# Handing one-hot chunks from VectorE to TensorE in pieces of up to eight

### Which function is being tuned?

```python
h_neigh = feat @ W_neigh
h_sparse = _maxk(h_neigh, 32)
msg = h_sparse[src]                                   # 200000 edges
summed = jax.ops.segment_sum(msg, dst, num_segments=n)
deg = jax.ops.segment_sum(jnp.ones((src.shape[0],)), dst, num_segments=n)
neigh = summed / jnp.maximum(deg, 1.0)[:, None]
return h_self + neigh
```

### What does the change do?

VectorE raised a semaphore once per chunk and asked once per chunk whether its slot was free; TensorE waited once and signalled once per chunk. Now the chunks of a unit are cut into pieces of at most eight. VectorE waits once for all slots of a piece, writes its one-hots and signals once; TensorE waits once, does all matmuls of the piece and signals once. The 16 slots stay. A wait for a slot is now a wait for the whole piece that last held it.

```diff
+    PIECE = COUNT_HOT // 2
...
+    Piece = namedtuple("Piece", "number at chunks closes")
+    PIECES = []
+    for unit in UNITS:
+        for offset in range(0, unit.chunks, PIECE):
+            held = min(PIECE, unit.chunks - offset)
+            PIECES.append(Piece(len(PIECES), unit.at + offset, held, unit.last and offset + held == unit.chunks))
+    PIECES_OF = [[piece for piece in PIECES if unit.at <= piece.at < unit.at + unit.chunks] for unit in UNITS]
...
-                    act.wait_ge(s_hot, UNITS[unit.number - STAGED].at + UNITS[unit.number - STAGED].chunks)
+                    act.wait_ge(s_hot, PIECES_OF[unit.number - STAGED][-1].number + 1)
...
-                for c in range(unit.at, unit.at + unit.chunks):
-                    lo, key = hot_slot(c)
-                    pe.wait_ge(s_hot, c + 1)
-                    m = pe.matmul(out, lo, key, start=(c == WINDOW_AT[unit.window]), stop=(c + 1 == WINDOW_AT[unit.window + 1]))
-                    m.then_inc(s_counts if c + 1 == WINDOW_AT[unit.window + 1] else s_hot_free, 1)
+                for piece in PIECES_OF[unit.number]:
+                    pe.wait_ge(s_hot, piece.number + 1)
+                    for c in range(piece.at, piece.at + piece.chunks):
+                        lo, key = hot_slot(c)
+                        m = pe.matmul(out, lo, key, start=(c == WINDOW_AT[unit.window]), stop=(c + 1 == WINDOW_AT[unit.window + 1]))
+                    m.then_inc(s_counts if piece.closes else s_hot_free, 1)
...
-                for u in range(unit.chunks):
-                    c, at = unit.at + u, unit.number % STAGED
-                    lo, key = hot_slot(c)
-                    if c >= COUNT_HOT:
-                        free(c - COUNT_HOT)
-                    dve.tensor_scalar(lo, iota[:, 0:T], lo_staged[:, at, u:u + 1], None, ALU.is_equal)
-                    dve.tensor_scalar(key, iota[:, 0:KEYS], key_staged[:, at, u:u + 1], None, ALU.is_equal).then_inc(s_hot, 1)
+                for piece in PIECES_OF[unit.number]:
+                    if piece.at + piece.chunks > COUNT_HOT:
+                        free(piece.at + piece.chunks - 1 - COUNT_HOT)
+                    for c in range(piece.at, piece.at + piece.chunks):
+                        at, u = unit.number % STAGED, c - unit.at
+                        lo, key = hot_slot(c)
+                        dve.tensor_scalar(lo, iota[:, 0:T], lo_staged[:, at, u:u + 1], None, ALU.is_equal)
+                        last = dve.tensor_scalar(key, iota[:, 0:KEYS], key_staged[:, at, u:u + 1], None, ALU.is_equal)
+                    last.then_inc(s_hot, 1)
...
-                closed = sum(c >= end - 1 for end in WINDOW_AT[1:])
-                if c + 1 in WINDOW_AT:
+                held = next(piece for piece in PIECES if piece.at <= c < piece.at + piece.chunks)
+                closed = sum(piece.closes for piece in PIECES[:held.number + 1])
+                if held.closes:
                     dve.wait_ge(s_counts, closed)
                 else:
-                    dve.wait_ge(s_hot_free, c + 1 - closed)
+                    dve.wait_ge(s_hot_free, held.number + 1 - closed)
```

### Where does the old version spend its time?

One profiled execution on the slowest core, in us unless ns is written; L12 is line 12 of the kernel. 1 busy time (PEld: TensorE's weight loads), 2 busy tenths in 40 slices (PEclk: granted clock), 3 DMA queues, 4 the chain that ended last, 5 costly groups with the idle time before them and its releaser, 6 DMA issues.

```text
span 1880.7 us, 29660 instructions
## 1 busy us (share of the span) xinstructions
PE 1453.8 (77%) x6995; PEld 925.5 (49%) x6995; DVE 1296.1 (69%) x4748; ACT 292.7 (16%) x764; POOL 1160.1 (62%) x1260
## 2 busy tenths in 40 slices
PE   2698645376777698798798888989888888429998
PEld 1354344243444363465454645545455546325666
DVE  5999992276777659869769698686969596751111
ACT  1354321000000001111111111111111120002211
POOL 3255564677777777777777777675766574325122
PEclk9799866577778689999799998999999888659999
DMA  9122139333434343444344534343434443314000
GB/s 218 41 83 71 60 99 220 89 104 110 113 112 126 112 131 110 124 128 121 114 128 123 144 110 137 109 126 101 127 111 116 123 116 92 93 27 117 17 23 25
DMA packets 128351, 199.87 MB, mean 106 GB/s; under 512 B 37335, under 2 KB 89382, under 8 KB 128249
## 3 DMA queue, kind: packets, MB, share of 16 engines
q0 software_dynamic: 53616, 131.54, 25.2%
q10 hardware_dynamic: 38636, 40.69, 7.3%
q1 hardware_dynamic: 35997, 26.43, 6.3%
HBM read 162.33 MB, written 35.71 MB: 105 GB/s over the span
## 4 chain that ended last, share of the span: by engine, by line
PE 32%; DVE 30%; POOL 15%; issue 14%; DVEq 4%; SPq 3%; DMA 2%; POOLq 0%; ACT 0%
POOL ring L722 15%; DVE region_k L1456 7%; DVE region_k L1457 7%; PE bank L1099 6%; PE bank L1146 5%; PE bank L1160 4%; PE bank L1039 2%; PE bank L1052 2%; PE bank L953 2%; PE bank L1025 2%; SPq L530 2%; DVEq L1440 2%; DVE region_r L1341 1%; PE bank L987 1%; DVE region_r L1337 1%
## 5 line engine op out<-in xcount | busy, mean ns | idle before, releaser
L722 POOL DMA_INDIRECT ring<-rows_d,stage x928 | 973.2, 1049 | 385.0 <-issue 267.7
L1052 PE MATMUL bank<-ring,region_v 128*125 x1084 | 353.7, 450 | 149.5 <-SPq L585 149.3
L1039 PE MATMUL bank<-region_k 128*125 128x500 f16 x978 | 360.6, 442 | 47.8 <-DVE region_k L1457 28.7
L1456 DVE TENSOR_SCALAR region_k<-iota,region_k 128x125 f16<-128x125 f16 x978 | 304.9, 312 | 132.3 <-PE bank L1039 123.0
L1457 DVE TENSOR_SCALAR region_k<-iota,region_k 128x500 f16<-128x500 f16 x978 | 361.2, 369 | 0.0
L1052 PEld LDWEIGHTS bank<-ring,region_v 128*125 x1084 | 162.2, 150 | 259.9 <-issue 191.4
L1039 PEld LDWEIGHTS bank<-region_k 128*125 128x125 f16 x978 | 141.4, 146 | 257.2 <-DVE region_k L1457 179.1
L1440 DVE SCALAR_TENSOR_TENSOR region_v<-iota,tile_start,dstT 128x500 f16 x271 | 198.2, 740 | 54.0 <-issue 22.4
L1053 PE MATMUL bank<-ones,region_v 128*125 128x2 f16 x1084 | 188.8, 174 | 0.0
L869 ACT ACTIVATE region_k<-bank 125x500 f16<-125x500 f32 (+1 forms) x117 | 67.7, 579 | 670.2 <-PE bank L1039 670.2
L1053 PEld LDWEIGHTS bank<-ones,region_v 128*125 x1084 | 165.7, 153 | 0.0
(11 more groups left out here) (307 smaller groups left out, 1992.2 us busy)
## 6 DMA issues: line engine op xcount, KB each, us to landing
ring<-rows_d,stage POOLq DMA_INDIRECT x928
kept_d<-region_v ACTq DMA_DIRECT2D x50, 252.0 KB
region_v<-xT_d ACTq DMA_DIRECT2D x53, 125.0 KB, 7.2
xT_d<-region_r ACTq DMA_DIRECT2D x51, 125.0 KB, 2.0
rows_d<-region_r SPq DMA_DIRECT2D x50, 125.0 KB
region_k<-in_x_dram ACTq DMA_DIRECT2D x50, 125.0 KB
out_dram<-region_v ACTq DMA_DIRECT2D x50, 125.0 KB
region_v<-in_x_dram SPq DMA_DIRECT2D x5, 1120.0 KB
```

The source lines that it names most:

```text
L722: pool.indirect_dma_start(out=ring[:, c, :], out_offset=None, in_=rows_d, in_offset=bass.IndirectOffsetOnAxis(ap=stage[:, c:c + 1], axis=0 ...
L1039: m = pe.matmul(out, lo, key, start=(c == WINDOW_AT[unit.window]), stop=(c + 1 == WINDOW_AT[unit.window + 1]))
L1052: m = pe.matmul(total, onehot_s, row_s, start=False, stop=False, skip_group_check=True)
L1456: dve.tensor_scalar(lo, iota[:, 0:T], lo_staged[:, at, u:u + 1], None, ALU.is_equal)
```

### How long did it take before?

| | |
|---|---|
| time, median of 3 runs | 1880.54 us (1878.36 to 1884.91) |
| the profiled execution's own time | 1882.49 us |
| its span in the profile | 1880.7 us |
| TensorE matmul busy | 1453.8 us (77%) |
| VectorE busy | 1296.1 us (69%) |
| GpSimd busy | 1160.1 us (62%) |
| ScalarE busy | 292.7 us (16%) |
| mean granted TensorE clock | 0.865 of full speed |

### What happened to the run time?

The kernel now needs 0.89% more time.

The kernel with the change takes 1899.49 us (median of 10 runs, 1891.57 to 1903.87), the kernel before took 1883.59 us beside it (10 runs, 1878.36 to 1885.67). The ratio is 1.0089, with a 95% interval of 1.0071 to 1.0106: slower by 15.9 us.

What follows compares the result with a forecast made beforehand. The prediction took VectorE and TensorE in turn to bound the counting. Late last pieces (9 us) and later returns (8 us) make 17 us; gathers absorb perhaps half, leaving 9 us: 1889 us, range 1872 to 1906 us.

Steps and rivals of the forecast that it cites:

- the handshakes themselves save nothing on VectorE: Between VectorE's one-hots in the counting: a signal and a wait cost next to nothing; steps 0.16 us without, 0.26 us with.
- the late start of the last piece: At the end of a position's units TensorE starts its last piece late: 0.3 to 0.5 us exposed, some 23 positions, about 9 us.
- the later return of a waiting VectorE: Where VectorE stands for full slots, 11 or so times, it resumes 1.3 us or more later; about 8 us reaches the end.
- the matmuls of a burst at 0.21 us each: TensorE's last piece in the counting: up to eight matmuls of 0.21 us left, 1.5 to 1.7 us, where it had one.
- what gathers absorb: Where GpSimd's gathers lead, they absorb perhaps half of the 17 us cost, leaving 9 us.
- The way to a faster time: Part of VectorE's 0.26 us step is handshake, say 0.03 us for each of 978 chunks: 1866 us; faster by over 0.3%: 0.16.

### Why was the prediction right on the time, and wrong on where it is lost?

**The main cause.** The change makes the kernel 15.9 us slower (1899.5 against 1883.6 us) because windows of 9 to 12 chunks are cut into a piece of 8 and a short rest, and slots are released by whole pieces. Then VectorE can't fill a piece before TensorE has finished the piece of 8 before it, and the two take turns instead of working side by side. In those positions VectorE's waits for TensorE in the counting grew from 2.9 us (one wait) to 29.3 us (eleven), and their stretch from 166.3 to 195.3 us. Cut into equal pieces, with nothing else changed, the kernel took 1879.3 us beside 1881.7 us of the kernel before; with the release put back to one per chunk and the late start of pieces kept, 1872.2 us; with pieces in the windows above 8 chunks alone, 1906.7 us.

**Right: the handshakes themselves save nothing on VectorE.** Its steps from one one-hot to the next are 0.16 and 0.26 us with and without a signal and a wait between chunks (medians over both whole traces). The Trainium skill, VectorE: DVE Perf Modes, section The DRAIN you can't avoid, says that a semaphore after each operation costs nothing over one after the last; the steps here agree. Fewer signals (819 fewer from each engine) gave VectorE nothing.

**Right in mechanism, too large in size: the late start of the last piece.** It was to expose 0.3 to 0.5 us in each of some 23 positions, 9 us or half of the loss. The time from the end of VectorE's last one-hot to the next position's first matmul shows it directly. After four windows of eight chunks it grew from 1.66 to 1.94 us, the 0.3 us that was forecast. But most windows are shorter, and their last piece ends inside the 1.18 us for which TensorE stood idle: over the 16 positions from 957.0 us on that no dense tile follows, that time grew by 0.12 us on average, in twelve of them by less than 0.1 us, and once by 1.14 us, behind a burst at half clock. It makes 1.9 us of the 5.3 us by which these positions are slower; what the rest is was not taken apart. And the kernels with late pieces and no turns are no slower than the kernel before.

**Wrong: the later return of a waiting VectorE.** The prediction took the 11 places where VectorE already stood for full slots, added one piece of 1.3 us or more to each, and let 8 us reach the end. This step failed, since the change makes new waits in places where VectorE had none: in the position with four windows of nine chunks it had no such wait, and now stands three times, 3.28, 3.09 and 3.35 us. Eight of the old places lie ahead of 688.4 us, where VectorE's waits grew from 108.9 to 114.4 us and the time between the first gate matmul and 688.4 us by 2.4 us only. That 16 slots hold two pieces of eight was not checked against the lengths that occur: it fails where a short rest stands between two pieces of 8. With the new waits, and last bursts that end late at half clock, the stretch costs 29.0 us where the term had 8.

**Wrong in size: the matmuls of a burst at 0.21 us each.** After a wait of 4.28 us the clock granted was 0.50, and nine matmuls took 3.98 us, where the counting before ran at 1.00 throughout. That about doubles such a turn of TensorE. The counting of that position, 36 chunks, took 15.2 us before and 26.0 us after. The low clock alone is the smaller part: with a release per chunk the granted clock there was 0.71, against 0.70, but VectorE waited 0.8 us in place of 9.7 us, and the position took 32.9 us in place of 42.0 us.

**Not foreseen: a gain in the small windows.** From 957.0 us on the kernel after is 12.8 us faster: 18.2 us less in the six dense positions and the six ahead of them, 5.3 us more elsewhere (each position rounded to 0.1 us). There, before, TensorE stood 4.16 us between its last counting matmul and the next position, and began the dense position at 0.57 of full clock; after it stands 0.89 us and begins at 0.98:

```profile
1053.40 1.07 PE L1008 MATMUL bank<-region_v,wg1g 128*64 128x125 f32 x4 [4.16 <-issue]
```

```profile
1085.38 0.61 PE L1017 MATMUL bank<-region_v,wg1g 128*64 128x125 f32 x4 [0.89 <-issue]
```

The windows of 1053 to 1058 us before and of 1085 to 1090 us after, the first five us of the dense position (granted clock third from the end):

```profile
1053.00:1058.00 5.00, 4.60 (x16) 3.69 (x17) 2.68 (x13) 0.00 (x0) 3.78 (x4) 0.57 0.77 219
```

```profile
1085.00:1090.00 5.00, 4.62 (x33) 4.03 (x33) 4.09 (x19) 0.59 (x2) 3.79 (x5) 0.98 0.55 146
```

That pieces in the small windows are the cause is shown by six traces: with pieces there this stretch took 611.8, 614.2, 615.2 and 615.5 us, without them 624.6 and 626.6 us. In the medians the gain is smaller: with pieces in the small windows alone the kernel took 1879.8 us beside 1881.7 us, and the interval includes no gain.

The gain goes with how late TensorE's last counting matmul ends. The six dense positions of this stretch in six traces give 36 starts. In the 17 where that matmul ended 1.84 us or more after VectorE's last one-hot, the dense position started 2.95 to 3.10 us after that one-hot; in the 19 where it ended 1.18 us or less after, 4.24 to 4.81 us. So a TensorE that finishes earlier starts the next position some 1.5 us later. Why it does is open: the profile puts the idle time down to issue, and no run took it apart.

**The sum.** The forecast of 1889 us was 17 us of cost, halved for what gathers absorb. The measured sum is another one: +4.8 up to 688.4 us (2.4 of it before the first position), +29.0, -0.4 and -12.8 us, which makes 20.6 us in the two traces and 15.9 us in the medians. That gathers absorb half of the cost is not borne out by the trace after (101.9 us against 102.3 in the stretch behind the loss). That the time fell into the range is in part luck: the cost was sized too small, and a gain that was not seen paid some of it back.

**The way to a faster time** was handshake time inside VectorE's 0.26 us step. It is not there. A faster kernel did come out of pieces, by 0.6%, but with the release per chunk, and in its trace the gain lies in 9.4 us behind 957.0 us, at the dense tiles and in the gaps ahead of them, and in 5.5 us in the stretch before that, while the stretch of the big windows took 6.8 us more than before.

### What carries over to other kernels?

When handing over in batches, check what a batch's last slot needs, with the batch lengths that really occur: a ring of twice the largest batch is double buffering only if batches fill it evenly. A short rest between two full batches turns it into taking turns. Splitting evenly, or signalling coarsely in one direction and releasing finely in the other, avoided this here at no cost (1879.3 and 1872.2 us beside 1881.7 us). The turns also cost TensorE its full clock, 0.70 on average against 1.00 in the worst position.

### What was not expected of the hardware?

- Between counting and a dense position TensorE stood 4.16 us, put down to issue, with no releaser in the trace, and then ran at 0.57 of full clock. Where its last counting matmul ended 1.84 us or more after VectorE's last one-hot, the same stretch of the program started the dense position 3.0 us after that one-hot, and where it ended 1.18 us or less after, 4.2 to 4.8 us: 17 and 19 starts in six traces, without an exception.
- A TensorE that was fed one matmul every 0.42 us, half as often as it starts them from full slots (every 0.21 us), kept its granted clock at 1.00 over 15.2 us of counting. The same number of matmuls in bursts of nine, with pauses of 3.33 to 4.28 us, ran at 0.70 over the 26.0 us (0.50 in the first burst).
